# Products of split operands ordered so that those with the head come first

**Profiler page.** One profiled execution on the slowest core, in us unless ns is written; L12 is line 12 of the kernel. 1 busy time (PEld: TensorE's weight loads), 2 busy tenths in 40 slices (PEclk: granted clock), 3 DMA queues, 4 the chain that ended last, 5 costly groups with the idle time before them and its releaser, 6 DMA issues. The chain is left out here.

```text
span 788.4 us, 16245 instructions
## 1 busy us (share of the span) xinstructions
PE 662.5 (84%) x4681; PEld 491.2 (62%) x4682; DVE 592.2 (75%) x1649; ACT 452.1 (57%) x868; POOL 244.9 (31%) x295
## 2 busy tenths in 40 slices
PE   5799579999899989989997999599999999999000
PEld 4685335647465564746554687488888889887000
DVE  5836878889797988989789779376767767675493
ACT  3126357573746557384664744467676766765287
POOL 2000202121706335080523354033434333334132
PEclk9999799999999999999998999799999999999555
DMA  4603325253453635335662583454334444220783
GB/s 135 204 0 115 53 80 82 80 108 112 135 115 111 121 121 115 100 111 121 226 125 67 163 282 109 123 149 142 109 116 144 141 145 145 84 82 17 229 280 133
DMA packets 81775, 99.11 MB, mean 126 GB/s; under 512 B 7728, under 2 KB 71867, under 8 KB 81596
## 3 DMA queue, kind: packets, MB, share of 16 engines
q1 hardware_dynamic: 65308, 68.81, 27.9%
q0 software_dynamic: 16416, 29.67, 15.9%
HBM read 62.42 MB, written 33.68 MB: 122 GB/s over the span
## 5 line engine op out<-in xcount | busy, mean ns | idle before, releaser
L1678 POOL DMA_INDIRECT scratch_ys<-ye,place x78 | 83.0, 1064 | 159.7 <-ACT ye L1724 147.8
L52 PE MATMUL bank<-words 128*128 128x512 bf16 (+1 forms) x576 | 109.5, 345 | 8.4 <-DVE words L946 7.4
L52 PE MATMUL down<-words,h_s_e 128*128 x936 | 110.2, 274 | 1.0 <-DVE yb L1799 0.8
L52 PE MATMUL up<-xe_s,words 128*128 128x256 bf16 x936 | 110.1, 275 | 0.9 <-DVE xe_s L1815 0.9
L52 PEld LDWEIGHTS up<-xe_s,words 128*128 x936 | 92.3, 99 | 12.2 <-issue 1.3
L52 PEld LDWEIGHTS down<-words,h_s_e 128*128 128x128 bf16 x936 | 91.2, 98 | 13.9 <-issue 1.5
L52 PE MATMUL bank<-xn_s,mlp_w 128*128 128x512 bf16 x384 | 88.0, 387 | 8.1 <-DVE xn_s L720 8.1
L52 PEld LDWEIGHTS bank<-words 128*128 128x128 bf16 x576 | 55.3, 98 | 56.2 <-DVE words L946 9.1
L462 POOL DMA_INDIRECT scratch_zs<-rows,pos x64 | 73.4, 1147 | 44.3 <-DVE pos L1034 25.5
L52 PE MATMUL bank<-mlp_w,shared 128*128 128x256 bf16 x768 | 86.4, 273 | 0.0
L400 POOL TENSOR_TENSOR rs<-mv,eps_t 128x4 f32<-128x4 f32 x16 | 5.0, 310 | 246.5 <-DVE mv L710 246.5
(11 more groups left out here) (239 smaller groups left out, 1213.4 us busy)
## 6 DMA issues: line engine op xcount, KB each, us to landing
xr<-scratch_zs SPq DMA_DIRECT2D x39, 264.0 KB, 2.9
words<-scratch_ys SPq DMA_DIRECT2D x16, 514.0 KB, 8.8
scratch_abel<-staged SPq DMA_DIRECT2D x8, 514.0 KB, 3.7
abel_all<-scratch_abel SPq DMA_DIRECT2D x8, 514.0 KB, 5.9
x_in<-in_x SPq DMA_DIRECT2D x8, 512.0 KB, 4.9
words<-in_out_b_row SPq DMA_DIRECT2D x8, 512.0 KB, 3.6
x_res<-in_mlp_b_row SPq DMA_DIRECT2D x8, 512.0 KB, 3.6
words<-in_x POOLq DMA_DIRECT2D x8, 512.0 KB, 7.9
```

Of the source, the lines that this page charges most:

```text
L52: last = nc.tensor.matmul(dst, lhs(a, k), rhs(b, k), start=start and n == 0, stop=stop and n == total - 1)
L1678: nc.gpsimd.indirect_dma_start(out=ys_dram[:, :], out_offset=bass.IndirectOffsetOnAxis(ap=place[:, k, s:s + 1], axis=0), in_=ye[:, k % 2, ...
```

**Old kernel.**

| what | value |
|---|---|
| time, median of 3 runs | 793.02 us (789.99 to 794.43) |
| time of the profiled execution | 790.34 us |
| its span | 788.4 us |
| TensorE busy | 662.5 us, 84% |
| VectorE busy | 592.2 us, 75% |
| ScalarE busy | 452.1 us, 57% |
| GpSimd busy | 244.9 us, 31% |
| 140 to 420 us (the loop): TensorE, VectorE, ScalarE busy | 257.69, 239.08, 164.68 us of 280 |
| chain that ended last | TensorE 28%, VectorE 4%, ScalarE 2%, DMA 2% of the span; its first piece starts at 495.62 us |

**Task.**

```python
xn = _layernorm(x, norm1_w, norm1_b)
gate, gate_gate = split(xn @ gate_w + gate_b)               # silu on both
u = xn * silu(gate) @ state_w + state_b
Bm = silu(gate_gate) @ state_w + state_b
delta = softplus(mean(xn @ state_w + state_b))
y = _selective_scan(exp(-delta), delta * Bm * u)            # h = dA * h + dBu
x = x + y @ out_w + out_b                                   # projection
x2 = _layernorm(x, norm2_w, norm2_b)
x = x + gelu(x2 @ mlp_w1 + mlp_b1) @ mlp_w2 + mlp_b2        # MLP
...
abel_out = gelu(xn @ abel_w + abel_b)                       # branch
logits = xn @ moe_gate_w + moe_gate_b
topw, topi = top_k(logits, 2)                               # experts follow
```

**Change tried.** The helper that makes three products of each term gets a list of the pairs that it is to make. For the first two gate chunks, the first two MLP chunks, the first half of each projection bank and the first two branch blocks, the pairs with the activation's head are made first, behind a wait for the head; then comes the wait for the tail, and the pair with the tail closes each bank. The number of products is the same.

```diff
 def split_product(nc, dst, lhs, rhs, terms, start=True, stop=True):
+    return part_product(nc, dst, lhs, rhs, terms, ((0, 0), (0, 1), (1, 0)), start, stop)
+
+def part_product(nc, dst, lhs, rhs, terms, parts, start, stop):
     n, last = 0, None
-    total = 3 * terms
+    total = len(parts) * terms
     for k in range(terms):
-        for a, b in ((0, 0), (0, 1), (1, 0)):
+        for a, b in parts:
...
+            def first_gates(i):
...
+                pe.wait_ge(xn_head, i + 1)
+                for c in range(KC):
+                    part_product(nc, bank[c][:, :], weight(c), rows_of_step, KC, ((0, 0), (1, 0)), True, False)
+                pe.wait_ge(xn_tail, i + 1)
+                for c in range(KC):
+                    part_product(nc, bank[c][:, :], weight(c), rows_of_step, KC, ((0, 1),), False, True)\
+                        .then_inc(gate_done, 1)
+
             def gates(i, cs):
-                pe.wait_ge(xn_tail, i + 1)
...
             def mlp_up(j, ms):
-                pe.wait_ge(xn2_tail, j + 1)
-                wait(pe, v_r, 2 * j)
...
+                if 0 in ms:
+                    pe.wait_ge(xn2_head, j + 1)
+                    wait(pe, v_r, 2 * j)
+                    for m in range(2):
+                        part_product(nc, up_bank(m), weight(m), rows_of_step, KC, ((0, 0), (1, 0)), True, False)
+                    pe.wait_ge(xn2_tail, j + 1)
+                    for m in range(2):
+                        part_product(nc, up_bank(m), weight(m), rows_of_step, KC, ((0, 1),), False, True)\
+                            .then_inc(m_done, 1)
                 for m in ms:
+                    if m < 2:
+                        continue
                     if m >= 3:
                         pe.wait_ge(hf_r, HC * j + m - 2)
...
             def project(i):
...
+                pe.wait_ge(y_head, 2 * i + 2)
+                pe.wait_ge(q_r, 2 * i + 2)
+                for h in range(2):
+                    part_product(nc, token_pair(2 + h)[:, 0], tokens(2 * h), weight, KC, ((0, 0), (0, 1)), True, False)
                 pe.wait_ge(y_tail, 2 * i + 2)
                 for h in range(2):
-
-                    pe.wait_ge(q_r, 2 * i + h + 1)
-                    for n in (2 * h, 2 * h + 1):
-                        last = split_product(nc, token_pair(2 + h)[:, n % 2], lambda s, k: y_s[:, s, k, n * P:(n + 1) * P],
-                                             lambda s, k: out_w[:, s, k], KC)
-                    last.then_inc(out_done, 1)
+                    part_product(nc, token_pair(2 + h)[:, 0], tokens(2 * h), weight, KC, ((1, 0),), False, True)
+                    split_product(nc, token_pair(2 + h)[:, 1], tokens(2 * h + 1), weight, KC).then_inc(out_done, 1)
...
             def branch(j, i):
-                pe.wait_ge(z4T_tail, KC * (j + 1))
+                def of_tails(n):
+                    for k in range(KC):
+                        last = nc.tensor.matmul(branch_bank(j, n)[:, 0:TW + NE], z4T_s[:, KC + k, n * P:(n + 1) * P],
+                                                tok_h[:, k], start=False, stop=k == KC - 1)
+                    last.then_inc(ab_done, 1)
+
+                pe.wait_ge(z4T_head, KC * (j + 1))
...
                 for n in range(TT):
                     at = slice(n * P, (n + 1) * P)
+                    if n == KC:
+                        pe.wait_ge(z4T_tail, KC * (j + 1))
+                        for before in range(KC):
+                            of_tails(before)
...
                     for k in range(KC):
                         nc.tensor.matmul(out[:, 0:TW], z4T_s[:, k, at], tok_h[:, k, 0:TW], start=False, stop=False)
                         nc.tensor.matmul(out[:, 0:TW], z4T_s[:, k, at], tok_l[:, k], start=False, stop=False)
-                        last = nc.tensor.matmul(out[:, 0:TW + NE], z4T_s[:, KC + k, at], tok_h[:, k],
-                                                start=False, stop=k == KC - 1)
-                    last.then_inc(ab_done, 1)
+                    if n >= KC:
+                        of_tails(n)
...
-                gates(i, range(0, KC))
+                first_gates(i)
```

More of the change, by code:

```diff
@@ L1240, in turn1, with weight, rows_of_step @@
                 turn(z1, (6, 7) if i == 0 else (0, 1), zT_done)
+            def first_gates(i):
+                def weight(c):
+                    return lambda s, k: gate_w[:, s, k, c * P:(c + 1) * P]
+                def rows_of_step(s, k):
+                    return xn_s[:, s, k]
+                pe.wait_ge(xn_head, i + 1)
[5 more added lines that the diff above has]
+                        .then_inc(gate_done, 1)
             def gates(i, cs):
-                pe.wait_ge(xn_tail, i + 1)
                 for c in cs:
@@ L1279, in mlp_up, with up_bank, weight, rows_of_step @@
             def mlp_up(j, ms):
-                pe.wait_ge(xn2_tail, j + 1)
-                wait(pe, v_r, 2 * j)
+                def up_bank(m):
+                    return bank[5 + (2 + m) % 3][:, :]
+                def weight(m):
+                    return lambda s, k: mlp_w1[:, s, k, m * P:(m + 1) * P]
+                def rows_of_step(s, k):
+                    return xn2_s[:, s, k]
+                if 0 in ms:
[7 more added lines that the diff above has]
+                            .then_inc(m_done, 1)
                 for m in ms:
+                    if m < 2:
+                        continue
                     if m >= 3:
                         pe.wait_ge(hf_r, HC * j + m - 2)
-                    split_product(nc, bank[5 + (2 + m) % 3][:, :], lambda s, k: mlp_w1[:, s, k, m * P:(m + 1) * P],
-                                  lambda s, k: xn2_s[:, s, k], KC).then_inc(m_done, 1)
+                    split_product(nc, up_bank(m), weight(m), rows_of_step, KC).then_inc(m_done, 1)
             def states(i):
@@ L1309, in project, with weight, tokens @@
             def project(i):
+                def weight(s, k):
+                    return out_w[:, s, k]
+                def tokens(n):
+                    return lambda s, k: y_s[:, s, k, n * P:(n + 1) * P]
+                pe.wait_ge(y_head, 2 * i + 2)
+                pe.wait_ge(q_r, 2 * i + 2)
+                for h in range(2):
+                    part_product(nc, token_pair(2 + h)[:, 0], tokens(2 * h), weight, KC, ((0, 0), (0, 1)), True, False)
                 pe.wait_ge(y_tail, 2 * i + 2)
                 for h in range(2):
-                    pe.wait_ge(q_r, 2 * i + h + 1)
-                    for n in (2 * h, 2 * h + 1):
-                        last = split_product(nc, token_pair(2 + h)[:, n % 2], lambda s, k: y_s[:, s, k, n * P:(n + 1) * P],
-                                             lambda s, k: out_w[:, s, k], KC)
-                    last.then_inc(out_done, 1)
+                    part_product(nc, token_pair(2 + h)[:, 0], tokens(2 * h), weight, KC, ((1, 0),), False, True)
+                    split_product(nc, token_pair(2 + h)[:, 1], tokens(2 * h + 1), weight, KC).then_inc(out_done, 1)
             def token_bias():
```

**After the run.** Faster: a run takes 1.5% less time than it did.

| | before | after |
|---|---|---|
| time, median | 792.94 us (789.99 to 794.43, six runs) | 779.75 us (778.87 to 782.93, six runs) |
| ratio after / before, 95% interval | | 0.9845 (0.9819 to 0.9871) |
| span of the profiled execution | 788.4 us | 778.1 us |
| TensorE busy | 662.5 us | 663.2 us |
| VectorE busy | 592.2 us | 590.6 us |

The account below looks back on a forecast made before the run. The prediction followed VectorE, which runs almost without a break, as the bound of the loop. Six batches give 8 us, the rest 1 to 2 us: 793.0 - 9.5 = 783.5 us, range 777 to 789.5 us (8 times in 10).

Parts of the forecast that it names:

- not all of TensorE's waits come off the end: TensorE's waits for tails, whole run: not all 23 us is saved, as VectorE writes the tails almost without a break.
- the chain of GELUs hardly moves: Ahead of the branch's tails: first MLP bank closes 0.9 us later, against about 1 us of earlier start.
- The sum for one batch, 1.3 us: VectorE in one batch: waits of 0.28, 0.84 and 0.30 us go, less some 0.1 us of new waits.
- the projection gives only what VectorE had waited behind it: Sum behind the projection: projection ends about 0.9 us sooner, but VectorE gains only the 0.28 us it had waited.
- Six batches and the end: First stage: 8 us from six batches with a branch, 1 to 2 us from the batch without one and last MLP.
- The strongest way to slower: First MLP bank closing later delays ScalarE's GELUs by 0.9 us in each of eight batches: 800 us; chance of slower 0.03.

**Why the prediction was right.**

**The main cause** is that the branch no longer holds VectorE up. VectorE sets the pace of the loop: an extra 1.26 us of its work made a batch 1.24 us longer, while 0.88 us of extra products a batch left five batches at 224.57 against 224.13 us, and the kernel at 779.35 against 779.75 us. VectorE itself waits about 4.0 us a batch for ScalarE and GpSimd, and how far these share the pace is not shown. Of the branch's products, 18 now stand behind its tails where 28 stood. With the branch alone changed the kernel took 785.8 us against 792.8 us, and a batch 44.93 us against 46.37; the whole change gives 44.74 us and 779.75 us. The forecast was 783.5 us, in the right direction and by the right way, and 3.7 us too high.

Little of the 6 us between 785.8 and 779.75 us comes from such batches: five of them took 224.93 and 224.13 us. From their end to the turned rows of the last batch the kernel with the branch alone took 80.06 us and the changed one 74.20 us: TensorE waited 1.06 instead of 2.00 us ahead of the last projection and 2.2 instead of 3.5 us ahead of the last MLP, and its clock fell once in that stretch instead of twice.

**That not all of TensorE's waits come off the end: right.** TensorE had waited 22.9 us for the three tails that the change moves back, of the projection, the branch and the MLP. It waits 16.7 us less for them, but 4.5 us more ahead of the turned rows (the transposes of what VectorE normed) and 1.6 us for banks whose logits VectorE has yet to read. The 0.88 us of extra products a batch went into the first of these waits.

**That the chain of GELUs hardly moves: right.** VectorE starts the branch's tails 11.03 us behind the turned rows of the batch, where it was 11.17 us.

**The sum for one batch, 1.3 us: right in its direction, 0.3 us too small.** It was added up from three waits of VectorE: 0.28 us at the sum behind the projection, 0.84 us for the branch's last result, and 0.30 us at the step size, less 0.1 us of new waits. All three went, 1.42 us. Two things were not seen. The copies of the logits, which had come one by one behind ScalarE's GELUs, now run together: 0.65 us of work before (0.48 + 0.17), 0.37 us after. And the new waits are larger than 0.1 us: VectorE waits 0.38 us for the norm of the next batch. The measured batch is 1.63 us shorter; these terms, with 0.13 us less of waiting for the GELUs, make 1.42 + 0.28 + 0.13 - 0.38 = 1.45 us, and about 0.2 us is not placed.

**That the projection gives only what VectorE had waited behind it: right alone, but not a term of its own in the whole.** With the projection alone changed TensorE's wait for its tail fell by 0.87 us, and the batch by 0.38 us; the forecast gain was 0.28 us. But with the branch alone changed VectorE's wait of 0.28 us is gone as well; it waits 0.38 us for ScalarE's norm just ahead of that place. All other parts together add 0.19 us a batch to the branch's (44.93 to 44.74 us).

**Six batches and the end: nearly right.** The forecast was 8 us for six batches and 1 to 2 us for the batch without a branch and the last MLP. The traces give 7.5 us for the first five batches (233.17 against 224.13 us, less 1.5 us of the clock's fall), 1.3 us for the sixth up to the projection, and 2.5 us for the rest of the first stage, of which 1.3 us are lost again by the end of the kernel: about 10 us. The last MLP's wait went from 3.5 to 2.2 us, as forecast. Behind the loop the clock falls in both traces, so the last two of these numbers are not schedule alone. An estimate that counts the share of the clock not granted, in stretches of 2 us, has the kernel before lose 3.4 us at the last MLP, and the changed one 1.7 us there and 1.7 us later, so that these about cancel.

**What the forecast did not have: TensorE's clock.** In the kernel before, the clock could fall to half speed in the loop behind the 1.41 us wait ahead of the branch; one such fall made a batch 1.5 us longer. With that wait filled by nine products whose result nothing reads, the kernel before took 790.8 us instead of 792.4, with no fall in the loop. The change shortens that wait to 0.58 us, and its trace has no fall there. That adds 1.5 to 2.5 us to the 10 us of schedule, which makes 11.5 to 12.5 us; the interval of the ratio spans 10.2 to 14.4 us, with 13.2 us measured. The forecast's sum of 9.5 us is thus close to the share of the schedule, and by these figures the clock is 1.5 to 2.5 of the 3.7 us that it lacked.

**The strongest way to slower was named wrongly.** The forecast feared that the first MLP bank, closed after ten products instead of six, would delay the GELUs. With the MLP alone changed the kernel was in fact slower, 798.2 us, but its batch at full clock was 46.24 us, not longer than the 46.37 us before. What cost it was the 2.13 us for which TensorE then stood idle ahead of the branch: the clock fell in three batches, 10.6 us in that trace, and with the wait filled by unneeded products the same kernel took 788.5 us. In the trace of the whole change, where the branch's part fills most of that wait, it is 0.58 us, and no fall stands in the loop.

The gates' part was not tried alone; TensorE waits for their operand in neither trace.

**What to carry to other kernels.**

When an engine waits for another, ask first which of the two the loop's length follows: put spare work on each, and see which one the period pays for. Starting products at the head of a split operand pays where it shortens what stands behind the last tail, as it did in the branch (1.44 us a batch), and much less where the engine that makes the tails is busy anyway, as in the projection (0.38 us). A saved wait that only moves to a later place can do harm: in the kernel with the MLP alone changed two waits of 0.76 and 1.41 us became one of 2.13 us, and TensorE's clock fell behind three of the five, so compare the longest wait as well as their sum.

**What the hardware showed that was not expected.**

- Short idle times were enough to bring TensorE's clock down. The granted clock went from 1.00 to 0.50, from 2.4 to 1.2 GHz, just behind waits of 2.13 us (three of the five such waits with the MLP alone), of 1.99 us (with more VectorE work), and behind 1.41 us once in the kernel before and once with the projection alone, of five such waits in each. The same length of wait did not always bring it down. The Trainium skill, on the page "TensorE: Matmul & The Clock Gate", section "What's actually happening", names these two levels and says that the clock follows how busy the array has lately been; the stretches inside a fall agree, at 0.50.
- A fall in the loop made its batch longer by 1.5 us (before) to 4.4 us (50.61 against 46.24 us, MLP alone).
- Products with no use made a kernel faster: fifteen of them, 1.8 us, in each of six batches, took 9.7 us off the kernel with the MLP alone changed (798.2 to 788.5 us).
